# Exponentials over three banks of scores instead of two, in an attention and expert kernel

### Which function is being tuned?

```python
q = (x @ Wq).reshape(B, T, 16, 8)
k = jnp.repeat((x @ Wk).reshape(B, T, 4, 8), 4, axis=2)
v = jnp.repeat((x @ Wv).reshape(B, T, 4, 8), 4, axis=2)
scores = jnp.einsum('bqhd,bkhd->bhqk', q, k) * SCALE
weights = jax.nn.softmax(scores, axis=-1)
out = jnp.einsum('bhqk,bkhd->bqhd', weights, v)
...
x = x + layernorm(attention(layernorm(x)))
x = x + layernorm(experts(layernorm(x)))   # 32 experts, 4 chosen by each token, and a shared one
```

### Which lines change?

An exponential covers three banks. Scores are counted by banks in groups of three, which no longer end where a key tile or a query tile ends; two groups are in flight in the same six banks. The probabilities keep their space, as twelve banks. A key tile is weighed, and a step of the rest is done, in the turn of the group that holds the last bank it needs. Left out below are new names for the same places in `probs` and the names of the ring in two other views.

```diff
@@ -25,12 +25,14 @@
 KT = SEQ // P
 SEG = KT * GROUPS // 2
 PAIRS = TILES * SEG
+WIDE = 3
+GROUPS_OF_BANKS = -(-2 * PAIRS // WIDE)
 PARTS = [(0, 4), (4, 4), (8, 4), (12, 2), (14, 2)]
 LAST = len(PARTS) - 1
 EARLY = 2
 COPIED_FROM = 11
 SUM_BANKS = [0, 1, 6, 7]
-SBUFS, PBUFS = 3, 6
+SBUFS, PBUFS = 2, 4
 QBUFS = 3
 PV_BANK, ROUTE_BANK, TAIL_BANK = 6, 7, 5
 V_BANK, K_BANK = 6, 7
@@ -62,6 +64,11 @@
 def bank_of(k):
 
     return TAIL_BANK if k == LAST else ROUTE_BANK
+
+
+def group_of(p):
+
+    return (2 * p + 1) // WIDE
 
 
 def up_bank(c):
@@ -140,11 +147,12 @@
             return region[:, a:a + n].rearrange(f"p ({names}) -> p {names}", **{f"d{i}": w for i, w in enumerate(shape)})
 
         NM = HEADS * TILES
-        probs = sb("probs", [P, PBUFS, 2 * CH])
-        rowmax = probs[:, 0, 0:NM]
-        shift_parts = probs[:, 1, 0:NPART * NM].rearrange("p (a n) -> p a n", a=NPART)
-        qchosen = probs[:, 3, 0:2 * P].rearrange("p (r n) -> p r n", r=2)
-        shiftT = probs[:, 2, 0:NPART * NM].rearrange("p (k a n) -> p k a n", a=NPART, n=P)
+        probs = sb("probs", [P, PBUFS * WIDE, CH])
+        places = probs[:].rearrange("p (r a) n -> p r (a n)", a=2)
+        rowmax = places[:, 0, 0:NM]
+        shift_parts = places[:, 1, 0:NPART * NM].rearrange("p (a n) -> p a n", a=NPART)
+        qchosen = places[:, 3, 0:2 * P].rearrange("p (r n) -> p r n", r=2)
+        shiftT = places[:, 2, 0:NPART * NM].rearrange("p (k a n) -> p k a n", a=NPART, n=P)
         attT = sb("attT", [P, CT, CH])
         rstd2 = sb("rstd2", [P, CHUNKS, CT])
         minus2 = sb("minus2", [P, CHUNKS, CT])
@@ -593,15 +601,18 @@
                 sc.copy(attT[:, t % CT, :], banks[:, PV_BANK, :]).then_inc(pv_copied, 1)
 
             gates_at = {7 * SEG + 2: 0, 11 * SEG + 2: 1, 14 * SEG + 1: 2, PAIRS - 1: 3}
-            for p in range(PAIRS):
-                act.wait_ge(scores_ready, p + 1)
-                s = 2 * (p % SBUFS)
-                sc.activation(probs[:, p % PBUFS, :], banks[:, s:s + 2, :].rearrange("p a n -> p (a n)"),
+            for j in range(GROUPS_OF_BANKS):
+                act.wait_ge(scores_ready, j + 1)
+                n = min(WIDE, 2 * PAIRS - j * WIDE)
+                s, at = WIDE * (j % SBUFS), WIDE * (j % PBUFS)
+                sc.activation(probs[:, at:at + n, :].rearrange("p a n -> p (a n)"), banks[:, s:s + n, :].rearrange("p a n -> p (a n)"),
                               ACT.Exp, scale=SCALE).then_inc(exp_done, 1)
-                if p % SEG == 1 and p // SEG > COPIED_FROM:
-                    copy_sums(p // SEG - 1)
-                if p in gates_at:
-                    gate(gates_at[p])
+                for t in range(COPIED_FROM, TILES - 1):
+                    if j == group_of((t + 1) * SEG + 1):
+                        copy_sums(t)
+                for p, k in gates_at.items():
+                    if j == group_of(p):
+                        gate(k)
             copy_sums(TILES - 1)
 
 
@@ -752,20 +763,17 @@
                 last.then_inc(shift_psum, 1)
                 pe.wait_ge(q_shifted, 1)
 
-            def score_pair(p):
-
-                t, kt = p // SEG, p % SEG // 2
-                g = p % 2
-                if p % SEG == 0:
-                    pe.wait_ge(q_rounded, t + 1)
-                    if t % KT == 0:
-                        pe.wait_ge(k_rounded[t // KT * 2], 1)
-                if p % (KT * SEG) == SEG // 2:
-                    pe.wait_ge(k_rounded[t // KT * 2 + 1], 1)
-                keys = ((t // KT * 2 + kt // CT) * HALF + g) * CH + kt % CT * P
-                for side in range(2):
+            def score_group(j):
+
+                for i in range(j * WIDE, min((j + 1) * WIDE, 2 * PAIRS)):
+                    t, kt, g, side = i // (2 * SEG), i % (2 * SEG) // GROUPS, i % GROUPS // 2, i % 2
+                    if i % (2 * SEG) == 0:
+                        pe.wait_ge(q_rounded, t + 1)
+                    if t % KT == 0 and i % (CT * GROUPS) == 0:
+                        pe.wait_ge(k_rounded[t // KT * 2 + kt // CT], 1)
+                    keys = ((t // KT * 2 + kt // CT) * HALF + g) * CH + kt % CT * P
                     rows_of = slice(side * SIDE, side * SIDE + STACK)
-                    last = te.matmul(banks[:, 2 * (p % SBUFS) + side, :].rearrange("p (h n) -> p h n", h=REP),
+                    last = te.matmul(banks[:, i % (SBUFS * WIDE), :].rearrange("p (h n) -> p h n", h=REP),
                                      kst[rows_of, keys:keys + P], qst[rows_of, t % AHEAD, g * REP:(g + 1) * REP, :], start=True, stop=True)
                 last.then_inc(scores_ready, 1)
 
@@ -773,14 +781,14 @@
 
                 return (pv_taken, t + 1) if t < COPIED_FROM else (pv_copied, t - COPIED_FROM + 1)
 
-            def weigh(p):
-
-                t, kt = p // SEG, p % SEG // 2
+            def weigh(m):
+
+                t, kt = m // KT, m % KT
                 if kt == 0 and t:
                     pe.wait_ge(*sums_out(t - 1))
                 for g in range(GROUPS):
-                    mm = te.matmul(banks[32 * g:32 * g + VW, PV_BANK, :], vals[:, g, (t // KT) * KT + kt, :],
-                                   probs[:, (p - 1 + g % HALF) % PBUFS, g // HALF * CH:(g // HALF + 1) * CH],
+                    place = (m * GROUPS + g % HALF * 2 + g // HALF) % (PBUFS * WIDE)
+                    mm = te.matmul(banks[32 * g:32 * g + VW, PV_BANK, :], vals[:, g, (t // KT) * KT + kt, :], probs[:, place, :],
                                    start=(kt == 0), stop=(kt == KT - 1))
                 if kt == KT - 1:
                     mm.then_inc(pv_ready, 1)
@@ -879,16 +887,18 @@
                 (14, 1): positions(2, None), (14, 4): turn(13, (pos_taken, 3)), (14, 7): turn_back(3), (14, 10): project(3),
                 (15, 3): turn(14, (proj_taken, 4)), (15, 6): turn_normed(3, (att_ready, 15)), (15, 9): score(3),
             }
-            for p in range(SBUFS):
-                score_pair(p)
-            for p in range(PAIRS):
-                pe.wait_ge(exp_done, p + 1)
-                if p + SBUFS < PAIRS:
-                    score_pair(p + SBUFS)
-                if p % 2:
-                    weigh(p)
-                if (p // SEG, p % SEG) in steps:
-                    steps[p // SEG, p % SEG]()
+            for j in range(SBUFS):
+                score_group(j)
+            for j in range(GROUPS_OF_BANKS):
+                pe.wait_ge(exp_done, j + 1)
+                if j + SBUFS < GROUPS_OF_BANKS:
+                    score_group(j + SBUFS)
+                for m in range(TILES * KT):
+                    if (m * GROUPS + GROUPS - 1) // WIDE == j:
+                        weigh(m)
+                for (t, s), step in steps.items():
+                    if group_of(t * SEG + s) == j:
+                        step()
 
 
             def shared_up(c):
@@ -1084,7 +1094,7 @@
                 dve.wait_ge(q_blank, 2 * (t + 1))
                 dve.wait_ge(q_stacked[t // CT] if t else q_first, Q_STACK)
                 if t >= AHEAD:
-                    dve.wait_ge(scores_ready, (t - AHEAD + 1) * SEG)
+                    dve.wait_ge(scores_ready, group_of((t - AHEAD + 1) * SEG - 1) + 1)
                 ve.tensor_copy(qst[:, t % AHEAD], qlanded.rearrange("r (h n) -> r h n", n=TOK)[:, :, t * P:(t + 1) * P]).then_inc(done or q_rounded, 1)
 
             def values():
```

More of the change, by code:

```diff
@@ L201, in build @@
                 for r in (0, 2)
-                for home in [probs[:, r:r + 2].rearrange("p r n -> p (r n)"), wgu_s[:, r:r + 2].rearrange("p r m e h -> p (r m e h)")]]
+                for home in [places[:, r:r + 2].rearrange("p r n -> p (r n)"), wgu_s[:, r:r + 2].rearrange("p r m e h -> p (r m e h)")]]
         banks = ctx.enter_context(nc.psum_tensor("banks", [P, 8, CH], F32))
```

### What does the profiler show before the change?

How to read it: one execution, slowest core, us unless ns; L and a number is a source line. 1 busy time by engine, 2 the same in 40 slices (tenths; PEclk the granted TensorE clock), 3 DMA queues, 4 the chain that set the end, 5 groups by cost and what they waited for, 6 DMA issues and landing times.

```text
span 485.0 us, 7542 instructions
## 1 busy us (share of the span) xinstructions
PE 450.7 (93%) x2707; PEld 213.2 (44%) x2707; DVE 210.5 (43%) x768; ACT 315.6 (65%) x413; POOL 186.8 (39%) x211
## 2 busy tenths in 40 slices
PE   5979999999999999999999988689999999999983
PEld 3532232333233333332333323356777777676531
DVE  6570220222863128641576656403343343433346
ACT  2537899999999999999999984313332323322314
POOL 4897000000101741017422736411666656566500
PEclk9995899999999999999999998899999999999997
DMA  3158879980000110001000117034564656610183
GB/s 103 66 122 134 171 132 214 349 331 1 1 1 8 49 35 2 0 2 56 30 2 10 38 46 240 6 101 112 167 182 135 187 164 187 180 36 21 33 325 86
DMA packets 46566, 49.31 MB, mean 102 GB/s; under 512 B 6549, under 2 KB 35229, under 8 KB 46528
## 3 DMA queue, kind: packets, MB, share of 16 engines
q1 hardware_dynamic: 41920, 42.71, 32.1%
q0 software_dynamic: 4608, 6.11, 3.9%
HBM read 28.99 MB, written 23.22 MB: 108 GB/s over the span
## 4 chain that ended last, share of the span: by engine, by line
PE 75%; DVE 9%; ACT 8%; issue 3%; DMA 2%; SPq 1%; POOL 1%; ACTq 0%; POOLq 0%; DVEq 0%
PE banks L782 22%; PE banks L946 15%; PE banks L768 15%; PE banks L965 9%; ACT probs L599 6%; PE banks L899 2%; PE banks L933 2%; PE banks L795 2%; DVE attT L1178 1%; PE banks L812 1%; PE banks L711 1%; POOL slots_dram L506 1%; PE banks L834 1%; PE banks L697 1%; DMA ksplit<-kparts 1%
## 5 line engine op out<-in xcount | busy, mean ns | idle before, releaser
L599 ACT ACTIVATE probs<-banks 128x1024 f32<-128x1024 f32 x256 | 238.6, 1069 | 11.7 <-PE banks L768 11.3
L782 PE MATMUL banks<-probs,vals 128*32 128x512 f32 x1024 | 140.1, 620 | 1.6 <-DVE attT L1178 0.6
L768 PE MATMUL banks<-qst,kst 34*128 34x512 f32 x512 | 104.1, 470 | 3.6 <-ACT probs L599 2.1
L515 POOL DMA_INDIRECT routed_dram<-region x80 | 78.2, 978 | 61.3 <-DVE region L1416 39.6
L506 POOL DMA_INDIRECT slots_dram<-rows,slot_u x64 | 63.2, 988 | 90.2 <-DVE slot_u L1310 48.6
L768 PEld LDWEIGHTS banks<-qst,kst 34*128 34x128 f32 x512 | 43.2, 188 | 104.5 <-ACT probs L599 95.4
L651 ACT ACTIVATE xnT<-banks 128x320 f32<-128x320 f32 x64 | 28.0, 437 | 81.1 <-PE banks L946 80.0
L946 PE MATMUL banks<-region 128*128 128x320 f32 x256 | 75.4, 437 | 1.8 <-ACT region L643 0.9
L946 PEld LDWEIGHTS banks<-region 128*128 128x128 f32 x256 | 45.8, 190 | 24.7 <-issue 9.2
L1405 DVE TENSOR_TENSOR region<-xnT,banks 128x320 f32<-128x320 f32 x64 | 31.2, 488 | 53.4 <-ACT xnT L651 53.4
L498 POOL COPY rows<-xf 128x512 f32<-128x512 f32 x14 | 8.5, 648 | 109.4 <-DVE xf L1228 108.0
(11 more groups left out here) (185 smaller groups left out, 383.7 us busy)
## 6 DMA issues: line engine op xcount, KB each, us to landing
slots_dram<-blank SPq DMA_DIRECT2D x16, 325.0 KB, 11.9
region<-slots_dram SPq DMA_DIRECT2D x32, 130.0 KB, 2.3
routed_dram<-zeros SPq DMA_DIRECT2D x16, 256.0 KB, 9.3
region<-L_ffn_wg_dram SPq DMA_DIRECT2D x16, 256.0 KB, 3.3
region<-L_ffn_wu_dram SPq DMA_DIRECT2D x16, 256.0 KB, 3.6
region<-L_ffn_wd_dram SPq DMA_DIRECT2D x16, 256.0 KB, 2.6
region<-qsplit SPq DMA_DIRECT2D x12, 256.0 KB, 7.8
qsplit<-qparts SPq DMA_DIRECT2D x4, 512.0 KB, 8.6
```

The costliest lines, as they stand in the source:

```text
L515: gp.indirect_dma_start(out=routed_dram[:, :], out_offset=bass.IndirectOffsetOnAxis(ap=yrow[:, k % XR, c:c + 1].bitcast(U32), axis=0), in_ ...
L599: sc.activation(probs[:, p % PBUFS, :], banks[:, s:s + 2, :].rearrange("p a n -> p (a n)"), ACT.Exp, scale=SCALE).then_inc(exp_done, 1)
L768: last = te.matmul(banks[:, 2 * (p % SBUFS) + side, :].rearrange("p (h n) -> p h n", h=REP), kst[rows_of, keys:keys + P], qst[rows_of, t % ...
L782: mm = te.matmul(banks[32 * g:32 * g + VW, PV_BANK, :], vals[:, g, (t // KT) * KT + kt, :], probs[:, (p - 1 + g % HALF) % PBUFS, g // HALF ...
```

### How long did it take before?

| | before |
|---|---|
| time, median of 3 runs | 485.28 us (484.48 to 485.62) |
| the profiled execution: its time, its span | 486.77 us, 485.0 us |
| TensorE (PE) busy | 450.7 us, 93% |
| scalar engine (ACT) busy | 315.6 us, 65% |
| VectorE (DVE) busy | 210.5 us, 43% |
| granted TensorE clock, mean | 0.972 |
| exponentials, first and last start | 35.9 and 286.2 us |

### What did the forecast say?

Scalar and tensor engine, both nearly full between about 36 and 288 us, were taken to bound the kernel. 485.3 - 6 saved on exponentials + 3 lost again gave about 482.5 us, range 477 to 490.

### Faster or slower?

New time over old: 1.1194, so slower.

| | before | after |
|---|---|---|
| time, median of 4 runs | 485.21 us (484.48 to 485.62) | 542.86 us (541.58 to 545.24) |
| the profiled execution: its time, its span | 486.77, 485.0 us | 541.58, 539.8 us |
| granted TensorE clock, mean | 0.972 | 0.884 |
| TensorE busy | 450.7 us, 93% | 502.1 us, 93% |
| scalar engine busy | 315.6 us, 65% | 316.5 us, 59% |

The ratio is 1.1194, with a 95% interval of 1.1162 to 1.1226: slower by 58 us. Three kernels of the experiments had executions more than 1.5% above their fastest one, which the ratios leave out; they are told where they stand.

A forecast was written before the change was run, and what follows sets the result against it.

The forecast's parts named there:

- the tensor engine's term: Attention's tensor work: 1.66 us a key tile, 212 us for 128, about 236 with turns and small steps, unchanged.
- The prediction's own way to a slower kernel: Scalar engine runs dry during a weighing and a turn: 0.3 us at some 40 steps, 12 us lost, about 491; chance 0.32.
- 85 fewer: 1 to 10 us saved, I take 6: Exponentials on the scalar engine: 171 instructions instead of 256 save 1 to 10 us, taken as 6.
- The fixed part: Part of each 0.932 us exponential on the scalar engine that doesn't depend on width: between 0.01 and 0.12 us.
- four scores of a key tile at 0.66 us: Scores on the tensor engine: four take 0.66 to 0.67 us, with a weighing of 1.00 making 1.66 a key tile.
- Two groups in flight instead of three: Less in hand for the scalar engine while the tensor engine weighs and turns: with too even loads, 3 us lost.

### Why was the prediction wrong?

It forecast 482.5 us, with 477 to 490 as its range; the change took 542.86. The step that failed is the tensor engine's term: the prediction let the scores cost what they had cost, and gave the granted clock no term at all. Main cause: the odd groups of three keep the tensor engine at half clock from 36 to 148 us, where the kernel before was back at full by 52. 49 groups went through there at 2.29 us each, against 1.55 for the later ones at full clock: 36 us of the 58, or more. It was shown by giving the lone third score of 14 groups a partner in the other half of the rows, which took no time of its own (1.15 us from scores to weighing, with it or without): the clock was full by 44 us and the kernel took 503.93 us, 39 less. The early groups then came 1.47 us apart, and 49 x (2.29 - 1.47) is 40 us. With the same 14 products put behind the lone score, in the same half, it took 539.06, and the half clock lasted to 129 us. The prediction's own way to a slower kernel, with 0.32, was the scalar engine running dry, for about 491 us; it had the sign, but neither the cause nor the size.

- Scalar engine, "85 fewer: 1 to 10 us saved, I take 6". This step failed in its size. Four wide exponentials back to back took 5.64 us and six narrow ones 5.61, and the busy sum went from 238.6 to 239.6 us: not even the lower end was there. Back to back, the time goes by width (0.47 us a bank both ways). The fixed part was worked out from two slopes of durations, 0.80 and 0.90 ns an element; the first compares an activation (437 ns) with a copy (692 ns), and neither is a measure of how neighbours of one shape follow each other.
- Tensor engine, four scores of a key tile at 0.66 us, of which the prediction said "none of this becomes less" and allowed for no rise. It became more, and this step failed outright: two scores from the two halves of the rows run side by side, so three take 0.66 us as four did. Twelve banks cost 0.24 us more, 10 us in all by these slots. With one overlap in twelve banks taken from the kernel before, and three pairs in flight as ever, three of four executions took 491.87 to 496.97 us, about 8 more than the kernel before beside them (484.52); the fourth, at half clock in part of its first 30 us already, took 500.38.
- The clock stood nowhere in the sum. The trace of the kernel before had it: 0.57 from 36 to 52 us. The prediction read only a stretch at full clock; the length of the half clock, left out of it, depends on what the engine does then. The Trainium skill, "TensorE: Matmul & The Clock Gate", Part 1, says that the throttled state is the default and that activity releases it. The trace agrees that it is released under work, as in the kernel before by 52 us; but records that filled 111.70 of 112 us did not release it until their end, and here the measurement decides.
- Two groups in flight instead of three, put down at half of the 6 us saved, or at 12 us lost by the way to a slower kernel. The mechanism is there: idle time of the scalar engine until scores come is 18.9 us from 150 to 340 us after, and was 6.5 from 100 to 287 before; the lone scores have a part in it. With groups of two banks, whole pairs and two in flight, the kernel took 508.75 us at an early full clock, 24 us more than before, but that is a shallower depth than the change's; with groups of four and of two banks in turn, in the change's six banks, it took 509.21. Of the 18 us that the change still costs when its clock is lifted (503.93 against 485.85), 8 to 10 are the lost overlap, by the slots and the run just named; the rest, 8 to 10, is then this, by difference alone.

What stays open: why the lone scores hold the clock. With every key tile of the kernel before rearranged to lose an overlap, three times as many as in the change and three pairs in flight, the clock was full by 42 us all the same in the execution that was traced, and the time was 501.44 us. And with two groups in flight but whole pairs the clock was full by about 55 us or earlier. So neither by itself is the whole condition; in groups of three, filling the empty half undoes it.

### What carries over to other kernels?

Count products that run side by side as one slot, and ask of a new group size whether it splits them: an odd number of products that each use one half of the rows cost as much here as the next even one. Before joining instructions to save a fixed part, look at how far neighbours of the same shape already overlap, back to back. And read the granted clock where the change acts: a stretch at half clock isn't a fixed price, and a small change in the order of work can make it seven times as long.

### What did the hardware show that was not expected?

- A tensor engine with records in 111.70 of 112 us stayed at a granted clock of 0.50. It rose near 148 us, after six scores, a weighing and four transposes in a row; the same turn of four transposes at 80.4, 93.9 and 120.4 us had not lifted it. In the two other kernels whose traced half clock lasted past 100 us, it ended with a turn as well: at 129.4 us with the added products behind the lone score, and at 122.8 with idle products at the start. Why these turns and not the earlier ones, no run tells.
- Fourteen products that nobody reads, 0.63 us each by their records at half clock, brought 39 us beside a lone score; put behind it, 4 us.
- Once full, the clock stayed full under the same odd groups, from 148 to 340 us after and from 46 to 250 us with partners for the lone scores of 14 early groups only.
- With four idle products around its first scores the changed kernel had two levels, 496.1 to 499.0 us at a mean clock of 0.976 to 0.984, and 530.4 to 533.9 at 0.907 and 0.908; in the traced one of the slower two the clock fell near 41 us and stayed down for some 80 us.
